# Normalisation steps moved from GpSimd to VectorE in a two-layer transformer tower

## Chip, cores and metric

One core of a Trainium2 chip runs the whole program in one launch. The metric is the device time in microseconds (us), from launch to end. TensorE, VectorE, ScalarE, GpSimd and SyncE each work through their own instruction list in order and meet at semaphores.

## What is computed

For 16 items of 1024 tokens with 64 channels: token embedding by a real Fourier transform of patches and one matmul, then two layers of attention and feed-forward, each on a normalised input and added to the residual. Cut to what matters:

```python
def _layernorm(x, axis=-1, eps=1e-05):
    m = jnp.mean(x, axis=axis, keepdims=True)
    v = jnp.var(x, axis=axis, keepdims=True)
    return (x - m) / jnp.sqrt(v + eps)

h = _L0_tok_ref(x, L0_tok_W)
h = h + _L0_attn_ref(_layernorm(h, axis=-1), ...)   # 8 heads of 8, with a relative bias
h = h + _L0_ffn_ref(_layernorm(h, axis=-1), ...)    # routed residual layers
h = h + _L1_attn_ref(_layernorm(h, axis=-1), ...)   # 8 heads of 8
h = h + _L1_ffn_ref(_layernorm(h, axis=-1), ...)    # 8 experts, top 2 by a gate
return h
```

There are four normalisations per item, 64 in all, each of a tile of 128 partitions by 8 token groups by 64 channels in f32.

## The kernel before

The attention of one layer of one item is 128 tiles: 4 super-tiles of 32, each with 4 heads. For every tile TensorE makes scores in natural order (`nat`, L837), VectorE takes their row maximum (`tile_max`, L1257), TensorE makes the scores again in transposed order with the maxima as extra rows (`st`, L857), ScalarE takes the exponential (`prob`, L1061), and TensorE multiplies with the values (`acc`, L871, once per four tiles). `nat` runs 46 tiles (SUPER + LEAD) ahead of `st`. It has three PSUM banks in a ring, `st` has two. A `nat` matmul waits on `nat_free` until VectorE has read the bank three uses back.

After the last `nat` of a super-tile VectorE joins its maxima (`neg_max`, L1264). GpSimd splits the result into three bf16 parts (`split_max`, L1417 to L1423, four short steps, each waiting for the one before). TensorE turns the parts with one matmul into a bank of the same ring (L820), VectorE copies them out (L1248), and SyncE writes them by DMA into the extra rows. In tiles counted modulo 32, `neg_max` and the split are issued in tile 17, the turning matmul and the copy in tile 23.

The rest of the model is "side work": stages written by hand into slots of the tile loop (`side_schedule`). A *pair* is 256 tiles, layer 0 of one item and layer 1 of another. There are 15 pairs, a first and a last phase of 128 tiles each, and a serial part at the start and at the end. On TensorE the side stages of a slot are issued ahead of its tile. On VectorE and GpSimd they come behind that slot's maximum or split. `side_parts` cuts a stage into parts, which `put` sets two tiles apart (`every=2`). A stage of one part stands in one slot.

A normalisation is the stages LN1 and LN2, each of one part, and TR, which transposes the result on TensorE (L714). VectorE makes the sum (L1162) in LN1 and the sum of squares (L1165) in LN2. All between is GpSimd's: in LN1 mean (L1342), subtraction (L1345) and square (L1347), in LN2 variance (L1351), power -0.5 (L1354) and product (L1356). The semaphore `ln_d` counts VectorE's two steps, `ln_p` GpSimd's six. In a full pair the stages stand in these slots (LN1, LN2, TR): "m" 16, 22, 30; "0" 105, 111, 119; "a" 144, 150, 158; "1" 180, 186, 194. In the middle part of pair 0 and of pair 14 (`short_middle_of`) they are four tiles apart and TR follows six tiles behind LN2. In slots 150 and 151, behind LN2 "a", GpSimd also has the additions HO1 (L1387) and BO (L1391) on tiles of 128x512.

Of the kernel before, what the change touches and what calls it, by code (L numbers as in the profile page):

```python
# [25 lines left out]
ALU = mybir.AluOpType  # L26
ACT = mybir.ActivationFunctionType
AX = mybir.AxisListType
# [63 lines left out]
def side_parts(stages):  # L92

    for name, b, *more in stages:
        n = {"RL": 8 * PARTS, "SCR": 1 + PARTS}.get(name, max(len(SIDE_BANKS.get(name, ())), 1))
        for k in range(n):
            yield (name, b, k, k == n - 1, *more)
# [211 lines left out]
def tower_kernel(nc, x, w_dft, dft, const, onehot, qk_w, v_w, pw, qk_scale, wi, routed, shared, wo, bo,  # L309
                 table, route, wg, w1, b2, w2, out):  # L310
    with ExitStack() as ctx:
# [765 lines left out]
        def _(eng):  # L1077
# [62 lines left out]

            def side_stage(stage, n):
                name, b, k, is_last, *more = stage
                if name == "ZK":
# [8 lines left out]
                elif name == "LN1":  # L1152
                    src = {"0": h0n, "a": h0c, "1": h1n, "m": h1c}[more[0]]
                    k = n["LN1"]
                    eng.wait_ge(ln_p, at(6 * k))
                    if more[0] == "0":
                        eng.wait_ge(h0n_ready, at(b + 1))
                    elif more[0] == "1":
                        eng.wait_ge(h1n_ready, at(b + 1))
                    else:  # L1160
                        eng.wait_ge(hres, at(n["PROJ"]))
                    eng.tensor_reduce(ln_s[:, 0, :], src[:, :, :], AX.X, ALU.add).then_inc(ln_d, 1)  # L1162
                elif name == "LN2":
                    eng.wait_ge(ln_p, at(6 * n["LN2"] + 3))
                    eng.tensor_reduce(ln_s[:, 2, :], sq[:, :, :], AX.X, ALU.add).then_inc(ln_d, 1)  # L1165
# [134 lines left out]
        def _(eng):  # L1300
# [3 lines left out]
            def alone(_):  # L1304

                eng.sem_inc(pool_passed, 1)
# [22 lines left out]
            def wide(col):  # L1329
                return ln_s[:, col, :].unsqueeze(2).to_broadcast([P, JT, 64])  # L1330

            def side_stage(stage, n):
                name, b, _, is_last, *more = stage
                if not is_last:
                    return
                if name == "LN1":
                    src = {"0": h0n, "a": h0c, "1": h1n, "m": h1c}[more[0]]
                    k6 = 6 * n["LN1"]
                    alone(eng.wait_ge(ln_d, at(2 * n["LN1"] + 1)))
                    alone(eng.wait_ge(xt_ready, at(n["LN1"])))  # L1340
                    alone(eng.wait_ge(gate_d, at(6 * n["RANK"])))
                    eng.tensor_scalar(ln_s[:, 1, :], ln_s[:, 0, :], 1.0 / 64, 0.0, ALU.mult, ALU.add)\  # L1342
                        .then_inc(ln_p, 1)
                    alone(eng.wait_ge(ln_p, at(k6 + 1)))
# [171 lines left out]
```

## Time and profile before

| what | value |
|---|---|
| time, median of 3 runs | 4210.63 us (4209.2 to 4213.39) |
| time of the profiled execution | 4208.61 us |
| its span, first to last instruction | 4206.8 us |
| TensorE busy, mean granted clock | 3919.8 us (93%), 0.983 |
| VectorE busy | 2902.9 us (69%) |
| ScalarE busy | 2727.7 us (65%) |
| GpSimd busy | 859.5 us (20%) |
| chain that ended last, by engine | PE 67%, ACT 10%, DVE 8%, issue 7%, POOL 3% |

In rows of the profile PE is TensorE, PEld its weight load, DVE VectorE, ACT ScalarE, POOL GpSimd and SP SyncE. L1257 is line 1257 of the kernel. Matmuls are pipelined, so a busy TensorE is not one at its peak. A timeline row holds start and duration in us, then what ran. In brackets stands the engine's idle time just ahead of it and what ended it. Consecutive instructions of one kind are merged into one row (x4), and neighbours on VectorE overlap in their tails.

### The profile page before, as it was taken

The numbers are of one execution on the slowest core, as the hardware profiler recorded it, in microseconds if no ns is written. First come the engines' busy times: TensorE is split into PE (matmuls) and PEld (weight loads), VectorE is DVE, ScalarE is ACT, GpSimd is POOL, SyncE is SP. The second block draws the span as 40 slices with busy tenths as digits, with TensorE's granted clock in tenths as the row PEclk, the third lists the DMA queues.
The fourth block names the chain that finished last, engine by engine and source line by source line (L and its number), as shares of the span: only waits on it lengthen the run. The fifth ranks groups of instructions, "written<-read, shape, count | busy, mean of one in ns | idle before, by whom it ended". The sixth has DMA issues, their size and how long they took to land.

```text
span 4206.8 us, 62368 instructions
## 1 busy us (share of the span) xinstructions
PE 3919.8 (93%) x21509; PEld 1301.6 (31%) x21509; DVE 2902.9 (69%) x4956; ACT 2727.7 (65%) x4896; POOL 859.5 (20%) x1263
## 2 busy tenths in 40 slices
PE   6988999999999999999999999999999999999896
PEld 3223323232332323323232332323323233332222
DVE  4866857677675766857677775766857677676661
ACT  0656767667676666767667676666767667676564
POOL 4122212121211312212121211312212121211211
PEclk7999999999999999999999999999999999999998
DMA  5113201212121122201212121122201211111100
GB/s 103 37 31 57 40 20 32 53 37 42 32 41 36 31 42 49 42 19 31 53 37 41 32 41 36 31 41 49 42 19 31 52 38 42 32 31 26 30 2 6
DMA packets 119068, 156.37 MB, mean 37 GB/s; under 512 B 24847, under 2 KB 66575, under 8 KB 118717
## 3 DMA queue, kind: packets, MB, share of 16 engines
q1 hardware_dynamic: 118753, 152.38, 17.7%
q8 instruction: 172, 2.82, 0.3%
q14 instruction: 143, 1.17, 0.1%
HBM read 120.01 MB, written 29.36 MB: 36 GB/s over the span
## 4 chain that ended last, share of the span: by engine, by line
PE 67%; ACT 10%; DVE 8%; issue 7%; POOL 3%; DMA 1%; SPq 1%; POOLq 0%; ACTq 0%; DVEq 0%
PE acc L871 17%; PE st L857 17%; PE nat L837 16%; DVE tile_max L1257 5%; PE side L802 3%; PE side L699 2%; ACT hidden L1032 2%; ACT prob L1061 2%; PE side L676 2%; PE side L788 2%; PE side L756 1%; ACT hidden L977 1%; DVE ln_s L1162 1%; POOL centred L1345 1%; PE side L721 1%
## 5 line engine op out<-in xcount | busy, mean ns | idle before, releaser
L1257 DVE TENSOR_REDUCE tile_max<-nat 128x1 f32<-128x512 f32 x4096 | 2598.2, 684 | 1140.3 <-PE nat L837 1120.4
L1061 ACT ACTIVATE prob<-st 128x512 f32<-128x512 f32 x4096 | 2297.6, 596 | 1332.4 <-PE st L857 1279.3
L857 PE MATMUL st<-q_rows,k_rows 99*128 99x512 bf16 x4096 | 1570.9, 384 | 71.6 <-ACT prob L1061 55.4
L837 PE MATMUL nat<-k_rows,q_rows 96*128 96x512 bf16 x4096 | 1447.5, 385 | 56.2 <-DVE tile_max L1257 40.5
L871 PE MATMUL acc<-prob,v_padded 128*32 128x512 f32 x8192 | 1095.5, 607 | 1.0 <-ACT prob L1061 1.0
L857 PEld LDWEIGHTS st<-q_rows,k_rows 99*128 99x128 bf16 x4096 | 397.9, 97 | 1316.8 <-ACT prob L1061 1035.9
L837 PEld LDWEIGHTS nat<-k_rows,q_rows 96*128 96x128 bf16 x4096 | 401.4, 98 | 595.5 <-DVE tile_max L1257 348.3
L1417 POOL TENSOR_SCALAR max_parts<-neg_max 128x16 bf16<-128x16 f32 x128 | 26.3, 206 | 1664.7 <-DVE neg_max L1264 1204.5
L871 PEld LDWEIGHTS acc<-prob,v_padded 128*32 128x32 f32 x8192 | 161.4, 108 | 338.3 <-issue 278.1
L1342 POOL TENSOR_SCALAR ln_s<-ln_s 128x8 f32<-128x8 f32 x64 | 13.0, 203 | 974.0 <-DVE ln_s L1162 974.0
L802 PE MATMUL side<-hidden,w 128*64 128x512 f32 x512 | 136.5, 616 | 0.0
L699 PE MATMUL side<-x_rows,w_patch 128*128 128x512 f32 x248 | 119.8, 628 | 9.2 <-DMA x_rows<-in_x 9.2
L1354 POOL TENSOR_TENSOR ln_s<-ln_s,const 128x8 f32<-128x8 f32 x64 | 105.6, 1650 | 12.1 <-POOL ln_s L1351 12.1
L788 PE MATMUL side<-ln_rows,w 64*128 64x512 f32 x256 | 74.0, 656 | 32.1 <-ACT hidden L1032 30.8
L1032 ACT ACTIVATE hidden<-side,b 128x512 f32<-128x512 f32 x128 | 81.0, 684 | 13.8 <-PE side L790 13.6
L1032 ACT ACTIVATE hidden<-st,b 128x512 f32<-128x512 f32 x128 | 81.0, 686 | 1.1 <-PE st L790 1.1
L788 PE MATMUL st<-ln_rows,w 64*128 64x512 f32 x256 | 71.2, 634 | 0.5 <-ACT hidden L1032 0.5
L1362 POOL TENSOR_SCALAR hidden<-hidden 128x1024 bf16<-128x1024 f32 x32 | 33.6, 1050 | 183.7 <-ACT hidden L977 183.7
L1364 POOL TENSOR_TENSOR hidden<-hidden 128x1024 f32<-128x1024 f32 x32 | 68.2, 2132 | 6.2 <-POOL hidden L1362 6.2
L1368 POOL TENSOR_TENSOR hidden<-hidden 128x1024 bf16<-128x1024 f32 x32 | 68.2, 2132 | 5.9 <-POOL hidden L1366 3.5
L1356 POOL TENSOR_TENSOR centred<-centred,ln_s 128x512 f32<-128x512 f32 x64 | 66.7, 1043 | 11.4 <-POOL ln_s L1354 11.4
L1347 POOL TENSOR_TENSOR squares<-centred 128x512 f32<-128x512 f32 x64 | 66.7, 1042 | 11.7 <-POOL centred L1345 11.7
(129 smaller groups left out, 2106.7 us busy)
## 6 DMA issues: line engine op xcount, KB each, us to landing
q_rows<-q_scratch SPq DMA_DIRECT2D x576, 64.0 KB
k_rows<-k_scratch SPq DMA_DIRECT2D x192, 192.0 KB
x_rows<-in_x SPq DMA_DIRECT2D x62, 512.0 KB, 6.8
q_scratch<-hidden SPq DMA_DIRECT2D x32, 384.0 KB
k_scratch<-hidden SPq DMA_DIRECT2D x96, 128.0 KB
group_weights<-in_routed SPq DMA_DIRECT2D x64, 129.0 KB, 2.2
q_rows<-max_rows SPq DMA_DIRECT2D x512, 3.0 KB
out_h<-out_rows SPq DMA_DIRECT2D x16, 256.0 KB, 2.1
```

Source lines behind the costliest of these rows:

```text
L676: mm = eng.matmul(both[par][:, j * cols:j * cols + cols], rows[half, j * P:j * P + P], w[half, :], start=(j == 0), stop=True, skip_group_c ...
L699: mm = eng.matmul(bk[:, :], Wf[:, j, :, :].rearrange("p a o -> p (a o)"), xv[:, :, j, :], start=(j == 0), stop=(j == 3))
L788: eng.matmul(both[par][:, :], W1[half, e, :], XT[half, :], start=True, stop=False)
L802: mm = eng.matmul(SIDE[1][half, :], w, m, start=(e < 0), stop=(e == E - 1), skip_group_check=True)
L837: eng.matmul(NAT[place % len(NAT)][:, :], QA[u][0:K_NAT, h, c:c + P], KA[u][0:K_NAT, h, kh * 512:kh * 512 + 512], start=True, stop=True)\
L857: eng.matmul(ST[n % 2][:, :], KA[u][0:K_ALL, h, t * P:t * P + P], QA[u][0:K_ALL, h, half * 512:half * 512 + 512], start=True, stop=True)\
L871: mm = eng.matmul(ACC[32 * hh:32 * hh + 32, :], VZ[buffer_of(a, b)][:, t, HEADS * g + hh, :], prob[:, (first_tile + hh) % TILES, :], start ...
L1032: eng.activation(HE[:, e, par * 512:par * 512 + 512], both[par][:, :], ACT.Gelu, bias=b1[:, e:e + 1]).then_inc(he_ready, 1)
L1061: eng.activation(prob[:, n % TILES, :], ST[n % 2][:, :], ACT.Exp).then_inc(exp_done, 1)
L1257: eng.tensor_reduce(mx[:, q % 2, j // 8, j % 8 // 2, j % 2:j % 2 + 1], NAT[place % len(NAT)][:, :], AX.X, ALU.max).then_inc(nat_free, 1)
L1354: eng.tensor_tensor(ln_s[:, 4, :], ln_s[:, 3, :], half_pow, ALU.pow).then_inc(ln_p, 1)
L1364: eng.tensor_tensor(QF[:, :], QF[:, :], PT[:, 0, :], ALU.subtract).then_inc(split_p, 1)
```

## The change

LN1 and LN2 get three parts each, so that a normalisation has six, in slots two tiles apart (LN2 starts six tiles behind LN1, four in the short middle parts). VectorE does sum and mean in the first part, the subtraction in the second, the square in the third, sum of squares and variance in the fourth, nothing in the fifth, and the product in the sixth. GpSimd keeps the power, issued in the slot of the fourth part. VectorE now waits for its own steps through `ln_d` and `ln_p`, for the transposed rows of the normalisation before (`xt_ready`) and the gate (`gate_d`) ahead of the subtraction, and for GpSimd's power ahead of the product. The arithmetic is the same.

```diff
@@ -92,7 +92,7 @@
 def side_parts(stages):
 
     for name, b, *more in stages:
-        n = {"RL": 8 * PARTS, "SCR": 1 + PARTS}.get(name, max(len(SIDE_BANKS.get(name, ())), 1))
+        n = {"RL": 8 * PARTS, "SCR": 1 + PARTS, "LN1": 3, "LN2": 3}.get(name, max(len(SIDE_BANKS.get(name, ())), 1))
         for k in range(n):
             yield (name, b, k, k == n - 1, *more)
 
@@ -1138,8 +1138,12 @@
                 for par in range(2):
                     eng.wait_ge(side_free[par], at(n[f"bank{par}"] + 1))
 
+            def wide(col):
+                return ln_s[:, col, :].unsqueeze(2).to_broadcast([P, JT, 64])
+
             def side_stage(stage, n):
                 name, b, k, is_last, *more = stage
+                part = k
                 if name == "ZK":
                     eng.wait_ge(st_ready, ATTN if b == 1 else ATTN * (2 * B - 2))
                     eng.memset(KA[b][64:K_MAX, :, :], 0.0).then_inc(keys_clear, 1)
@@ -1151,18 +1155,38 @@
                     eng.sem_inc(h0n_ready, 1)
                 elif name == "LN1":
                     src = {"0": h0n, "a": h0c, "1": h1n, "m": h1c}[more[0]]
-                    k = n["LN1"]
-                    eng.wait_ge(ln_p, at(6 * k))
-                    if more[0] == "0":
-                        eng.wait_ge(h0n_ready, at(b + 1))
-                    elif more[0] == "1":
-                        eng.wait_ge(h1n_ready, at(b + 1))
+                    k6 = 6 * n["LN1"]
+                    if part == 0:
+                        eng.wait_ge(ln_p, k6)
+                        if more[0] == "0":
+                            eng.wait_ge(h0n_ready, at(b + 1))
+                        elif more[0] == "1":
+                            eng.wait_ge(h1n_ready, at(b + 1))
+                        else:
+                            eng.wait_ge(hres, at(n["PROJ"]))
+                        eng.tensor_reduce(ln_s[:, 0, :], src[:, :, :], AX.X, ALU.add).then_inc(ln_d, 1)
+                        eng.wait_ge(ln_d, 2 * n["LN1"] + 1)
+                        eng.tensor_scalar(ln_s[:, 1, :], ln_s[:, 0, :], 1.0 / 64, 0.0, ALU.mult, ALU.add)\
+                            .then_inc(ln_p, 1)
+                    elif part == 1:
+                        eng.wait_ge(xt_ready, at(n["LN1"]))
+                        eng.wait_ge(gate_d, at(6 * n["RANK"]))
+                        eng.wait_ge(ln_p, k6 + 1)
+                        eng.tensor_tensor(xc[:, :, :], src[:, :, :], wide(1), ALU.subtract).then_inc(ln_p, 1)
                     else:
-                        eng.wait_ge(hres, at(n["PROJ"]))
-                    eng.tensor_reduce(ln_s[:, 0, :], src[:, :, :], AX.X, ALU.add).then_inc(ln_d, 1)
+                        eng.wait_ge(ln_p, k6 + 2)
+                        eng.tensor_tensor(sq[:, :, :], xc[:, :, :], xc[:, :, :], ALU.mult).then_inc(ln_p, 1)
                 elif name == "LN2":
-                    eng.wait_ge(ln_p, at(6 * n["LN2"] + 3))
-                    eng.tensor_reduce(ln_s[:, 2, :], sq[:, :, :], AX.X, ALU.add).then_inc(ln_d, 1)
+                    k6 = 6 * n["LN2"]
+                    if part == 0:
+                        eng.wait_ge(ln_p, k6 + 3)
+                        eng.tensor_reduce(ln_s[:, 2, :], sq[:, :, :], AX.X, ALU.add).then_inc(ln_d, 1)
+                        eng.wait_ge(ln_d, 2 * n["LN2"] + 2)
+                        eng.tensor_scalar(ln_s[:, 3, :], ln_s[:, 2, :], 1.0 / 64, EPS, ALU.mult, ALU.add)\
+                            .then_inc(ln_p, 1)
+                    elif part == 2:
+                        eng.wait_ge(ln_p, k6 + 5)
+                        eng.tensor_tensor(xc[:, :, :], xc[:, :, :], wide(4), ALU.mult).then_inc(ln_p, 1)
                 elif name == "QV":
                     eng.wait_ge(vc_done, at(n["QV"]))
                     for par in range(2):
@@ -1326,35 +1350,14 @@
             eng.wait_ge(s_pool, SET_POOL)
             eng.wait_ge(s_dma, N_SET[s_dma])
 
-            def wide(col):
-                return ln_s[:, col, :].unsqueeze(2).to_broadcast([P, JT, 64])
-
             def side_stage(stage, n):
-                name, b, _, is_last, *more = stage
+                name, b, k, is_last, *more = stage
+                if name == "LN2" and k == 0:
+                    alone(eng.wait_ge(ln_p, 6 * n["LN2"] + 4))
+                    eng.tensor_tensor(ln_s[:, 4, :], ln_s[:, 3, :], half_pow, ALU.pow).then_inc(ln_p, 1)
                 if not is_last:
                     return
-                if name == "LN1":
-                    src = {"0": h0n, "a": h0c, "1": h1n, "m": h1c}[more[0]]
-                    k6 = 6 * n["LN1"]
-                    alone(eng.wait_ge(ln_d, at(2 * n["LN1"] + 1)))
-                    alone(eng.wait_ge(xt_ready, at(n["LN1"])))
-                    alone(eng.wait_ge(gate_d, at(6 * n["RANK"])))
-                    eng.tensor_scalar(ln_s[:, 1, :], ln_s[:, 0, :], 1.0 / 64, 0.0, ALU.mult, ALU.add)\
-                        .then_inc(ln_p, 1)
-                    alone(eng.wait_ge(ln_p, at(k6 + 1)))
-                    eng.tensor_tensor(xc[:, :, :], src[:, :, :], wide(1), ALU.subtract).then_inc(ln_p, 1)
-                    alone(eng.wait_ge(ln_p, at(k6 + 2)))
-                    eng.tensor_tensor(sq[:, :, :], xc[:, :, :], xc[:, :, :], ALU.mult).then_inc(ln_p, 1)
-                elif name == "LN2":
-                    k6 = 6 * n["LN2"]
-                    alone(eng.wait_ge(ln_d, at(2 * n["LN2"] + 2)))
-                    eng.tensor_scalar(ln_s[:, 3, :], ln_s[:, 2, :], 1.0 / 64, EPS, ALU.mult, ALU.add)\
-                        .then_inc(ln_p, 1)
-                    alone(eng.wait_ge(ln_p, at(k6 + 4)))
-                    eng.tensor_tensor(ln_s[:, 4, :], ln_s[:, 3, :], half_pow, ALU.pow).then_inc(ln_p, 1)
-                    alone(eng.wait_ge(ln_p, at(k6 + 5)))
-                    eng.tensor_tensor(xc[:, :, :], xc[:, :, :], wide(4), ALU.mult).then_inc(ln_p, 1)
-                elif name == "QK":
+                if name == "QK":
                     q = n["QK"]
                     for par in range(2):
                         alone(eng.wait_ge(side_free[par], at(n[f"bank{par}"] + 1)))
```

## Rows read from the trace of the kernel before

**Rows 1.** The page, part 1: busy us (share of the span) xinstructions, by engine.

```profile
PE 3919.8 (93%) x21509; PEld 1301.6 (31%) x21509; DVE 2902.9 (69%) x4956; ACT 2727.7 (65%) x4896; POOL 859.5 (20%) x1263
```

**Rows 2.** Who waited for whom, TensorE: us in total, times, longest us.

```profile
PE nat L837 <- DVE tile_max L1257: 40.5, 114, 3.3
PE nat L820 <- POOL max_parts L1423: 36.3, 47, 3.9
```

**Rows 3.** Timeline of VectorE in a stretch without side work.

```profile
2229.66 2.48 DVE L1257 TENSOR_REDUCE tile_max<-nat 128x1 f32<-128x512 f32 x4 [0.45 <-PE nat L837]
2232.59 2.48 DVE L1257 TENSOR_REDUCE tile_max<-nat 128x1 f32<-128x512 f32 x4 [0.45 <-PE nat L837]
```

**Rows 4.** Timeline of TensorE, the same: fourth matmul, next group's first.

```profile
2230.41 0.39 PE L837 MATMUL nat<-k_rows,q_rows 96*128 96x512 bf16 x1
...
2232.17 0.38 PE L837 MATMUL nat<-k_rows,q_rows 96*128 96x512 bf16 x1
```

**Rows 5.** Timeline of VectorE at a normalisation "m".

```profile
2015.69 0.19 DVE L1264 TENSOR_REDUCE neg_max<-tile_max 128x16 f32<-128x32 f32 x1
2015.79 2.48 DVE L1257 TENSOR_REDUCE tile_max<-nat 128x1 f32<-128x512 f32 x4
2018.71 0.69 DVE L1257 TENSOR_REDUCE tile_max<-nat 128x1 f32<-128x512 f32 x1 [0.44 <-PE nat L837]
...
2019.91 0.27 DVE L1248 CAST max_rows<-nat 48x128 bf16<-48x128 f32 x1
```

**Rows 6.** Timeline of TensorE, the same stretch.

```profile
2019.53 0.24 PE L820 MATMUL nat<-ident_b,max_parts 128*48 128x128 bf16 x1 [0.86 <-POOL max_parts L1423]
...
2020.58 0.38 PE L837 MATMUL nat<-k_rows,q_rows 96*128 96x512 bf16 x1
...
2022.34 0.38 PE L837 MATMUL nat<-k_rows,q_rows 96*128 96x512 bf16 x1
```

**Rows 7.** Timeline of GpSimd, the same stretch: the split begins.

```profile
2018.06 0.20 POOL L1417 TENSOR_SCALAR max_parts<-neg_max 128x16 bf16<-128x16 f32 x1
```

**Rows 8.** Groups by line, GpSimd: count, busy us, mean ns, idle before.

```profile
L1354 POOL TENSOR_TENSOR ln_s<-ln_s,const 128x8 f32<-128x8 f32 x64 | 105.6, 1650 | 12.1 <-POOL ln_s L1351 12.1
...
L1356 POOL TENSOR_TENSOR centred<-centred,ln_s 128x512 f32<-128x512 f32 x64 | 66.7, 1043 | 11.4 <-POOL ln_s L1354 11.4
...
L1391 POOL TENSOR_TENSOR h0c<-h0c,b_out 128x512 f32<-128x512 f32 x16 | 20.3, 1269 | 0.0
```

**Rows 9.** Timeline at a normalisation "0", VectorE and TensorE.

```profile
2123.45 1.29 DVE L1257 TENSOR_REDUCE tile_max<-nat 128x1 f32<-128x512 f32 x2 [0.45 <-PE nat L837]
...
2130.36 0.24 PE L820 MATMUL nat<-ident_b,max_parts 128*48 128x128 bf16 x1 [0.37 <-POOL max_parts L1423]
```

**Rows 10.** Groups by line and form, VectorE: both operands in SBUF.

```profile
L1218 DVE TENSOR_TENSOR centred<-gate_scores 128x512 f32<-128x512 f32 x16 | 11.1, 691 | 2.1
```

**Rows 11.** Timeline of VectorE: a step and one that depends on it.

```profile
2005.59 0.35 DVE L1180 RECIPROCAL reciprocals<-side 128x32 f32<-128x32 f32 x1
2005.97 0.43 DVE L1183 TENSOR_TENSOR squares<-side,reciprocals 128x256 f32<-128x256 f32 x1
```

**Rows 12.** Timeline of VectorE at a normalisation "1".

```profile
2196.07 0.69 DVE L1257 TENSOR_REDUCE tile_max<-nat 128x1 f32<-128x512 f32 x1 [0.69 <-PE nat L837]
```

**Rows 13.** Instructions of L1404: duration ns min/median/max, first and last start us.

```profile
L1404 POOL TENSOR_TENSOR centred<-centred,const x16: 1544/1547/1549, 516.1 to 4170.9; 128x512 f32<-128x512 f32 x16
L1404 POOL TENSOR_TENSOR squares<-squares,const x16: 1257/1273/1282, 517.6 to 4172.4; 128x512 f32<-128x512 f32 x16
```

**Rows 14.** Timeline of TensorE in the serial part at the end.

```profile
4165.73 1.09 PE L714 MATMUL side<-const,centred 128*128 128x128 f32 x4 [9.25 <-POOL centred L1356]
```

## The prediction

> **What bounds the kernel now.** I read the busy shares first. TensorE is busy 93% of the span and VectorE 69% [rows 1], so at first sight VectorE has 30% to give away. That share is an average, and what counts is where VectorE has its idle time. So I went on to the waits of TensorE [rows 2] and then to the timeline, first of a stretch without side work [rows 3, 4], then of a stretch with a normalisation [rows 5 to 7].
>
> The stretch without side work repeats every four tiles, in 2.93 us (the reductions start at 2229.66 and again at 2232.59) [rows 3]. In it VectorE takes four maxima, 0.60 us from start to start (2.48 us for four, of which the last one's tail overlaps), and idles 0.45 us; next to the 2.39 us of four starts the group has 0.53 us to spare. That idle time stands in one place only: in front of the group's first maximum. Its end, 2229.66 + 0.68 = 2230.34, releases the bank for the group's fourth `nat` matmul, which starts at 2230.41 [rows 3, 4], 0.06 us later. So VectorE already sits on TensorE's path there. If it comes late to the first maximum of a group, the fourth `nat` moves by as much, and with it the scores, the values matmuls and the next group (fourth `nat` to next first: 2230.41 to 2232.17, 1.76 us). In short: **of VectorE work put into a group of four tiles, 0.53 us are free and the rest is paid by TensorE**. An idle share of 30% says nothing of this.
>
> The second thing on TensorE's path is GpSimd: 47 times the matmul that turns the maxima (L820) waited for the split of the maxima (L1423), 36.3 us together [rows 2]. In the timeline the cause is visible. The negated maximum is ready at 2015.69 + 0.19 = 2015.88 [rows 5], but GpSimd begins the split at 2018.06 [rows 7], since it works through the subtraction and the square of a normalisation first, 1.04 us each (as the product L1356 of the same size) [rows 8]. The matmul waits 0.86 us [rows 6].
>
> **What goes.** GpSimd loses five of six operations of each of 64 normalisations and keeps the power, 1.65 us [rows 8]. With subtraction and square gone the split can start just after 2015.88 and needs 1.4 us (four short steps), so it is done at about 2017.4, ahead of the matmul's turn (2019.53 - 0.86 = 2018.67). The wait of 0.86 us goes in the schedule's normalisations "m" (tile 16) and "a" (tile 144), and the one of 0.37 us in "0" (tile 105) [rows 9], where GpSimd's last multiplication stood in front of the split. Normalisation "1" (tile 180) has no split behind it and gains nothing.
>
> **What comes onto VectorE.** A subtraction or multiplication of 128x512 f32 from SBUF takes 0.69 us there (L1218) [rows 10], and 0.60 us from start to start, as a maximum does. The two small scalings wait for the reduction in front of them to end. A dependent step starts 0.03 us after the end (reciprocal 2005.59 + 0.35, product at 2005.97) [rows 11], and the operation behind a small one starts 0.10 us after it (neg_max at 2015.69, next maximum at 2015.79) [rows 5]. So reduction plus scaling takes 0.68 + 0.03 + 0.10 = 0.81 us in place of 0.60: 0.21 us more, twice. Per normalisation that is 0.21 + 0.60 + 0.60 + 0.21 + 0.60 = 2.22 us, of which 1.62 us come in the eight tiles up to the second reduction and 0.60 us four tiles later, in a group that has 0.53 us to spare. I take that last step at nothing in all four kinds. Uncovered it would be 0.07 to 0.6 us. It needs the power: 0.2 us to reach GpSimd, 1.65 us for the power, against 2.39 us of four maxima, so it should find its value ready. If it did not, the maxima queued behind it on VectorE would wait, and TensorE with them.
>
> The sum for **"m"**: 1.62 us are added ahead of the turned maxima's copy (L1248, 2019.91). The idle 0.44 us of VectorE ahead of tile 22 and 0.05 us of rounding and overlap absorb a part, so the copy moves by 1.13 us. It releases the bank of the `nat` at 2020.58, which has 2020.58 - 2020.18 - 0.06 = 0.34 us of slack [rows 5, 6]. So this `nat`, and the group start at 2022.34 behind it, move by 0.79 us. The removed wait of 0.86 us is inside this: it is gone, and TensorE waits for VectorE in its place. **"a"** has the same phase to super-tiles (tile 144 is 128 + 16): 0.79 us. **"0"**: 1.62 less the idle 0.45 us [rows 9] is a shift of 1.14 us at the fourth `nat` of the group behind; the removed 0.37 us comes off: 0.77 us. **"1"**: 1.62 less the idle 0.69 us [rows 12] is 0.90 us, with nothing removed.
>
> The shared access of VectorE and GpSimd to SBUF comes on top. The mask multiplication L1404 takes 1547 ns on `centred`, while VectorE still works on its own two-operand comparison, and 1273 ns on `squares` [rows 13]: GpSimd is held 0.27 us, about as long as the two overlap. No row shows VectorE held, so its bounds are 0 and the whole of the GpSimd operation it meets. The subtraction of "m" and "a" falls into the split (steps of 0.2 us): 0.14 us, 29 times, 4 us. The last multiplication of "a" meets the two additions queued behind the power (1269 ns, L1391) [rows 8]. It can wait 0 to 1.3 us, in a stretch with some slack. I take 0.3 us, 14 times, 4 us.
>
> From the schedule I count 15 "m", 14 "a", 14 "0" and 14 "1". That is 15 x 0.79 + 14 x 0.79 + 14 x 0.77 + 14 x 0.90 = 46 us, and with 8 us for SBUF 54 us.
>
> The serial ones: at the end of the program TensorE waits 9.25 us for a whole normalisation [rows 14]. There each large step falls from 1.04 + 0.18 us to 0.69 + 0.03 us, and the reduction no longer hands over to GpSimd for a scaling; three large steps give 1.5 us, the two scalings 0.7 us: 2.2 us less, and as much for the first item at the start. The second item's normalisation gives 1.4 us back: VectorE used to go on to its maxima while GpSimd took the power and the product, now it waits for the power and multiplies. The four normalisations of the two short middle parts (pair 0 and pair 14), packed two to four tiles apart, I take at 0, with bounds of -2 and +2 us each: GpSimd's latency falls, but the last product now queues behind VectorE's maxima.
>
> Sum: 54 - 4.4 + 1.4 = 51 us on the profiled execution's 4208.6 us (span 4206.8 us, 1.8 us around it): about 4259.5 us. The median of the runs lies 2 us above the profiled one, and the schedule by hand rounds each wait up. I forecast **4259 us**, 1.15% slower.
>
> A rule of the Trainium skill is weighed here. The page "SBUF — State Buffer", section Who interferes with whom, says that a VectorE instruction with two SBUF inputs and a GpSimd instruction that reads SBUF exclude each other, and that the one issued second waits for the whole of the first. The longer L1404 agrees, in the direction in which GpSimd is the second. All three new large steps have two SBUF inputs. By the rule at its hardest, "a" would wait for both additions; the time for that is the second rival's.
>
> **The rivals.**
> 1. *The new VectorE work is hidden* in its idle 31% [rows 1], and what is left is GpSimd's relief. Then the 36.3 us of waits go [rows 2], and 3 us in the serial parts: 4210 - 39 = 4171 us, faster. For it speaks that the pieces are spread two tiles apart, and each is hardly larger than one group's spare 0.53 us. Against it, two or three pieces fall into one group, and the 0.06 us at each fourth `nat` [rows 3, 4] and the 40.5 us that `nat` already waits for VectorE [rows 2]. It decides if the added work per group stays below 0.53 us; in tiles 18 to 21 of "m" I count 1.2 us. Chance 0.07.
> 2. *VectorE is held at SBUF by GpSimd.* In "a" the last product waits for the two additions, 1.3 us and not 0.3: 14 us more, and in the short middle parts 2 us each on the dense ones: 4259 + 14 + 4 = 4277 us. It decides from the point where GpSimd's queued additions follow each other without letting VectorE in. Chance 0.09.
> 3. *The two sides cancel.* If TensorE, released from the split, gets far enough ahead that about half the lateness of VectorE is absorbed, "m", "a" and "0" come to nothing, "1" keeps 0.45 us (14 times, 6 us), and the serial parts give 3 us: 4210 + 6 - 3 = 4213 us, which can't be told from no change. For it speaks that TensorE's wait for the split already hid lateness of VectorE; against it that the tile after the wait had only 0.34 us of slack [rows 5, 6]. Chance 0.08.
>
> **How the numbers follow.** Forecast 0.76 (4235 to 4275 by its own bounds), rivals 0.07, 0.09 and 0.08. A measurement of this kernel can tell about 0.2% (8 us) from no change. Faster 0.07, same 0.08, slower 0.85. The range leaves out rivals 1 and 3 and reaches over rival 2: 4228 to 4283 us.
>
> **What would show it.** GpSimd's busy time falls by about 64 x (3 x 1.04 + 2 x 0.2) = 225 us and VectorE's rises by 120 to 140 us. L820 waits for L1423 in only a few places, where it did in 47. `nat` L837 waits for VectorE some 55 to 90 us more than 40.5 us. At the end of the program the wait of TensorE is about 7 us. A pair of 256 tiles becomes 3 to 4 us longer, all of it in the four stretches named; in a quiet stretch the group stays at 2.93 us. I am wrong if pairs get shorter, if large steps on VectorE start closer than 0.6 us or take far over 0.7 us (held at SBUF), or if VectorE waits for the power in the loop.

## The result and the profile after

The changed kernel takes 4256.83 us (median, 4251.51 to 4263.59) against 4209.91 us before in the same set of runs: ratio 1.0114, 95% interval 1.0101 to 1.0126, 47 us slower. The profiled execution took 4251.5 us, 42.9 us more than the profiled one before. The forecast was 4259 us. In the changed kernel VectorE's lines behind the normalisation lie 24 further on (the maximum is L1281, the copy of the turned maxima L1272), and GpSimd's split is L1420 to L1426.

The page of the changed kernel, busy time by engine, and the chain that ended last, by engine. They answer to [rows 1].

```profile
PE 3944.7 (93%) x21509; PEld 1291.6 (30%) x21509; DVE 3043.1 (72%) x5276; ACT 2734.6 (64%) x4896; POOL 650.4 (15%) x943
...
PE 66%; DVE 15%; ACT 9%; issue 5%; DMA 1%; SPq 1%; POOL 0%; ACTq 0%; DVEq 0%; POOLq 0%
```

VectorE is 140 us busier and GpSimd 209 us less. In the chain VectorE goes from 8% to 15%, and GpSimd from 3% to 0%: the work has moved onto the path.

Who waited for whom on TensorE, to be read against [rows 2].

```profile
PE nat L837 <- DVE tile_max L1281: 78.3, 205, 5.1
...
PE side L714 <- DVE centred L1189: 23.2, 19, 7.4
PE nat L837 <- DVE max_rows L1272: 13.7, 43, 0.4
...
PE nat L820 <- POOL max_parts L1426: 3.9, 1, 3.9
```

The turning matmul L820 waited for the split 47 times, now once. `nat` waits for VectorE in its place, for maxima (78.3 us) and, as a new entry, for the copy of the turned maxima (13.7 us): 92.0 us, where it was 40.5 us. These 51.5 us more, less the 32.4 us that L820 no longer waits, are 19 us, and the kernel became 43 us longer. The idle times of TensorE understate what a wait costs, as the rows of "m" below show.

Timeline of VectorE at the same normalisation "m" as in [rows 5]: start, duration, line, what. L1167 is the sum, L1169 the mean, L1175 the subtraction, L1178 the square, L1183 and L1185 sum of squares and variance, L1189 the product.

```profile
2036.27 0.68 DVE L1167 TENSOR_REDUCE ln_s<-h1c 128x8 f32<-128x512 f32 x1
2036.98 0.17 DVE L1169 TENSOR_SCALAR ln_s<-ln_s 128x8 f32<-128x8 f32 x1
2037.06 0.68 DVE L1281 TENSOR_REDUCE tile_max<-nat 128x1 f32<-128x512 f32 x1
...
2038.48 0.68 DVE L1175 TENSOR_TENSOR centred<-h1c,ln_s 128x512 f32<-128x512 f32 x1
2039.08 1.28 DVE L1281 TENSOR_REDUCE tile_max<-nat 128x1 f32<-128x512 f32 x2
2040.27 0.68 DVE L1178 TENSOR_TENSOR squares<-centred 128x512 f32<-128x512 f32 x1
2040.87 1.28 DVE L1281 TENSOR_REDUCE tile_max<-nat 128x1 f32<-128x512 f32 x2
2042.07 0.67 DVE L1183 TENSOR_REDUCE ln_s<-squares 128x8 f32<-128x512 f32 x1
2042.78 0.17 DVE L1185 TENSOR_SCALAR ln_s<-ln_s 128x8 f32<-128x8 f32 x1
2042.86 0.28 DVE L1272 CAST max_rows<-nat 48x128 bf16<-48x128 f32 x1
2043.07 1.87 DVE L1281 TENSOR_REDUCE tile_max<-nat 128x1 f32<-128x512 f32 x3
2045.38 0.69 DVE L1281 TENSOR_REDUCE tile_max<-nat 128x1 f32<-128x512 f32 x1 [0.45 <-PE nat L837]
2045.99 0.68 DVE L1189 TENSOR_TENSOR centred<-centred,ln_s 128x512 f32<-128x512 f32 x1
```

From 2036.27 to 2043.07 VectorE has no gap. The idle time of [rows 5], 0.44 us ahead of tile 22, is used up. Sum to mean to next maximum takes 0.79 us (2036.27 to 2037.06), a large step 0.60 us. Only at 2045.38 does it wait again, and the product behind that lies in a group that has room.

TensorE in the same stretch, to be read against [rows 6].

```profile
2038.62 0.39 PE L837 MATMUL nat<-k_rows,q_rows 96*128 96x512 bf16 x1 [0.21 <-DVE tile_max L1281]
...
2040.69 0.24 PE L820 MATMUL nat<-ident_b,max_parts 128*48 128x128 bf16 x1
...
2041.61 0.39 PE L837 MATMUL nat<-k_rows,q_rows 96*128 96x512 bf16 x1 [0.36 <-DVE tile_max L1281]
2042.21 0.39 PE L837 MATMUL nat<-k_rows,q_rows 96*128 96x512 bf16 x1 [0.21 <-DVE tile_max L1281]
...
2043.20 0.39 PE L837 MATMUL nat<-k_rows,q_rows 96*128 96x512 bf16 x1 [0.38 <-DVE max_rows L1272]
...
2044.96 0.38 PE L837 MATMUL nat<-k_rows,q_rows 96*128 96x512 bf16 x1
```

The turning matmul (2040.69) no longer waits. The four `nat` around it wait 0.21, 0.36, 0.21 and 0.38 us for VectorE. That is 1.16 us of idle time, and before it was 0.19 us ahead of one `nat` and 0.86 us ahead of L820, 1.05 us; yet the stretch became 0.73 us longer. A matmul is drawn 0.38 us long, and the next one starts 0.22 us behind it when nothing is waited for (2042.21, then an `st` at 2042.43), so of each wait about 0.16 us stays hidden under the one ahead. Four short waits lose more than two. GpSimd in the same stretch:

```profile
2038.26 0.20 POOL L1420 TENSOR_SCALAR max_parts<-neg_max 128x16 bf16<-128x16 f32 x1 [14.88 <-PE nat L837]
2038.64 0.59 POOL L1422 TENSOR_TENSOR max_residue<-neg_max,max_parts 128x16 f32<-128x16 f32 x1 [0.18 <-POOL max_parts L1420]
```

The second step of the split takes 0.59 us and not 0.22 us. It overlaps the subtraction (2038.48 to 2039.16), which takes its usual 0.68 us. So GpSimd is the one that is held, and nobody waits for it. In "0" the same befalls the third step, 0.65 us and not 0.20 us.

In "a" it is the other way round. From the timeline of the changed kernel there, GpSimd and VectorE, then TensorE's transposition:

```profile
2188.33 1.27 POOL L1390 TENSOR_TENSOR h1c<-h1n,b_proj 128x512 f32<-128x512 f32 x1
...
2189.56 1.27 POOL L1394 TENSOR_TENSOR h0c<-h0c,b_out 128x512 f32<-128x512 f32 x1
2189.58 1.80 DVE L1189 TENSOR_TENSOR centred<-centred,ln_s 128x512 f32<-128x512 f32 x1
2191.30 3.67 DVE L1281 TENSOR_REDUCE tile_max<-nat 128x1 f32<-128x512 f32 x6
...
2191.68 0.63 PE L714 MATMUL side<-const,centred 128*128 128x128 f32 x4 [0.36 <-DVE centred L1189]
...
2193.77 1.13 PE L747 MATMUL side<-ln_rows,w_in 64*128 64x512 f32 x4
```

The product was due at 2189.58, when GpSimd had just begun the second addition. It takes 1.80 us in all 14 full pairs (1.09 and 1.11 us in the two short middle parts) and 0.68 us in "m", "0" and "1". TensorE pays 0.36 us of the 1.12 us, as a wait for the product itself. The six maxima behind the product run without a gap, and TensorE waits only 0.05 us for them, since its own side matmuls (0.63 and 1.13 us) make these groups longer.

In the serial parts, TensorE's transposition at the end, to be read against [rows 14]:

```profile
4210.13 1.09 PE L714 MATMUL side<-const,centred 128*128 128x128 f32 x4 [7.27 <-DVE centred L1189]
```

And VectorE at the start, the second item's sum and the first maximum behind its product:

```profile
83.03 0.69 DVE L1167 TENSOR_REDUCE ln_s<-h0n 128x8 f32<-128x512 f32 x1 [0.22 <-DVEq L1155]
...
88.27 0.69 DVE L1189 TENSOR_TENSOR centred<-centred,ln_s 128x512 f32<-128x512 f32 x1 [1.87 <-POOL ln_s L1357]
88.88 3.07 DVE L1281 TENSOR_REDUCE tile_max<-nat 128x1 f32<-128x512 f32 x5
```

The product waits 1.87 us for GpSimd's power, and the maxima behind it with it.

**Where the 3.5 us of a pair lie.** A tile is placed by the start of its exponential (L1061). A pair is the time from tile 0 of one to tile 0 of the next, cut into stretches of eight tiles; each number is the median of the pairs 1 to 13, and the last row adds up these medians. Only these stretches move by more than 0.02 us, apart from the one at tile 88, which lies between 5.95 and 6.19 us in all kernels, whatever the edit (0.17 us of the last row's 3.48 us). It is shortest in the kernel before, so any pair compared with that one carries up to 0.24 us of it:

| tiles | before | after | later | split cleared | best |
|---|---|---|---|---|---|
| 16 to 31 ("m") | 14.20 | 14.93 | +0.73 | 13.85 | 13.57 |
| 104 to 119 ("0") | 14.64 | 15.26 | +0.62 | 14.20 | 14.20 |
| 144 to 159 ("a") | 14.20 | 15.33 | +1.13 | 13.85 | 13.57 |
| 176 to 199 ("1") | 22.52 | 23.33 | +0.81 | 22.52 | 22.52 |
| all 256 | 252.30 | 255.78 | +3.48 | 251.24 | 250.71 |

Every other stretch is the same to 0.02 us, and in quiet groups VectorE shows the 0.45 us gap of [rows 3] unchanged. (The last two columns are the experiments `e4_split_clear` and `e9_best`.)

### The profile page after: what moved, and what is told of

Same layout as the page of the kernel before. It is cut to its first block, busy times and chain, and to the rows that moved or that the text cites. A ratio compares the mean times of both kernels' runs of the same rounds, so it can differ in the third digit from the quotient of the medians.

```text
span 4249.7 us, 61984 instructions
## 1 busy us (share of the span) xinstructions
PE 3944.7 (93%) x21509; PEld 1291.6 (30%) x21509; DVE 3043.1 (72%) x5276; ACT 2734.6 (64%) x4896; POOL 650.4 (15%) x943
## 4 chain that ended last, share of the span: by engine, by line
PE 66%; DVE 15%; ACT 9%; issue 5%; DMA 1%; SPq 1%; POOL 0%; ACTq 0%; DVEq 0%; POOLq 0%
PE acc L871 17%; PE st L857 17%; PE nat L837 15%; DVE tile_max L1281 9%; PE side L802 3%; ACT hidden L1032 2%; PE side L699 2%; ACT prob L1061 2%; PE side L676 2%; PE side L788 2%; PE side L756 1%; ACT hidden L977 1%; DVE centred L1175 1%; DMA q_rows<-max_rows 1%; PE side L721 1%
## 5 line engine op out<-in xcount | busy, mean ns | idle before, releaser
L1281 DVE TENSOR_REDUCE tile_max<-nat 128x1 f32<-128x512 f32 x4096 | 2601.7, 683 | 1058.5 <-PE nat L837 1036.9
L1061 ACT ACTIVATE prob<-st 128x512 f32<-128x512 f32 x4096 | 2305.2, 596 | 1373.5 <-PE st L857 1320.4
L837 PE MATMUL nat<-k_rows,q_rows 96*128 96x512 bf16 x4096 | 1465.1, 386 | 106.2 <-DVE tile_max L1281 78.3
L1420 POOL TENSOR_SCALAR max_parts<-neg_max 128x16 bf16<-128x16 f32 x128 | 26.6, 208 | 2151.9 <-DVE neg_max L1288 1251.1
L699 PEld LDWEIGHTS side<-x_rows,w_patch 128*128 128x128 f32 x248 | 49.3, 202 | 61.1 <-issue 48.8
L756 PE MATMUL side<-hidden,group_weights 128*128 128x256 f32 x256 | 66.0, 380 | 1.8 <-ACTq L996 1.8
L1189 DVE TENSOR_TENSOR centred<-centred,ln_s 128x512 f32<-128x512 f32 x64 | 60.1, 939 | 5.8 <-POOL ln_s L1357 5.8
```

The source lines that it names most:

```text
L699: mm = eng.matmul(bk[:, :], Wf[:, j, :, :].rearrange("p a o -> p (a o)"), xv[:, :, j, :], start=(j == 0), stop=(j == 3))
L756: mm = eng.matmul(bk[:, c:c + 256], WC[:, g, ll, 0:HID], HE[:, ll, g * 256:g * 256 + 256], start=(g % 2 == 0), stop=True, skip_group_check ...
L837: eng.matmul(NAT[place % len(NAT)][:, :], QA[u][0:K_NAT, h, c:c + P], KA[u][0:K_NAT, h, kh * 512:kh * 512 + 512], start=True, stop=True)\
L1061: eng.activation(prob[:, n % TILES, :], ST[n % 2][:, :], ACT.Exp).then_inc(exp_done, 1)
L1281: eng.tensor_reduce(mx[:, q % 2, j // 8, j % 8 // 2, j % 2:j % 2 + 1], NAT[place % len(NAT)][:, :], AX.X, ALU.max).then_inc(nat_free, 1)
```

## The experiments

The work theory is that of the prediction: VectorE's added work beyond what its group of four tiles has to spare is paid by TensorE. Its rivals are the handshake theory (the new waits cost, not the work) and the SBUF theory (the mutual exclusion of VectorE and GpSimd costs). Pairs below are medians by the same reading, before 252.30 us, after 255.78 us. The expectations quote 252.45 and 255.90 us, which are means.

### Small steps, all waits kept

```diff
+                    w = slice(0, JT if n["LN1"] < 2 else 1)
...
-                        eng.tensor_tensor(xc[:, :, :], src[:, :, :], wide(1), ALU.subtract).then_inc(ln_p, 1)
+                        eng.tensor_tensor(xc[:, w, :], src[:, w, :], wide(1)[:, w, :], ALU.subtract).then_inc(ln_p, 1)
```

and the same for square and product.

> The changed kernel with every wait, part and slot kept, but subtraction, square and product work on one of eight token groups (64 elements a partition, not 512) from the third normalisation on; seven eighths of each normalisation are left out. Work theory: what costs is VectorE's added work beyond 0.53 us per group of four tiles. The work ahead of the second reduction falls from 1.62 to about 0.7 us, inside what VectorE has to spare there, and GpSimd's relief is left alone: a full pair of 256 tiles goes from 255.9 to about 250.7 us (before: 252.45), the run to about 4178 us. Handshake theory: what costs are the new waits of VectorE on its own steps and on GpSimd's power: the pair stays at 255.5 or more, the run near 4250 us. SBUF theory: what costs is that VectorE and GpSimd exclude each other: short steps are hardly held either, so this run can't tell it from the first (the run with later additions does).

Measured: 4204.69 us, ratio to before 0.9993 (0.9983 to 1.0002), pair 252.94 us. The handshake theory falls as the main cause: with every wait in place 2.84 of the 3.48 us are gone. But the work theory's number is missed as well, by 2.2 us a pair. VectorE in "m" of this run,

```profile
2012.66 0.69 DVE L1283 TENSOR_REDUCE tile_max<-nat 128x1 f32<-128x512 f32 x1 [0.18 <-PE nat L837]
2013.27 0.68 DVE L1185 TENSOR_REDUCE ln_s<-squares 128x8 f32<-128x512 f32 x1
2013.98 0.17 DVE L1187 TENSOR_SCALAR ln_s<-ln_s 128x8 f32<-128x8 f32 x1
2014.06 0.28 DVE L1274 CAST max_rows<-nat 48x128 bf16<-48x128 f32 x1
```

and TensorE:

```profile
2012.56 0.24 PE L820 MATMUL nat<-ident_b,max_parts 128*48 128x128 bf16 x1
...
2014.40 0.39 PE L837 MATMUL nat<-k_rows,q_rows 96*128 96x512 bf16 x1 [0.38 <-DVE max_rows L1274]
```

VectorE is on time here (it idles 0.18 us ahead of 2012.66). Still the last `nat` of the group waits 0.38 us, for the copy of the turned maxima. Ahead of that copy stand, in one group, the maximum of tile 22, the second reduction and the scaling behind it. So two things were mis-sized: what the two scalings cost, and what GpSimd's relief is worth. The next runs take them one by one.

### The split cleared by three slots, GpSimd keeps all

```diff
-        put(16, "LN1", r - 1, "m")
+        put(14, "LN1", r - 1, "m")
...
-        put(111, "LN2", r + 2, "0")
+        put(110, "LN2", r + 2, "0")
```

and LN1 of "a" from 144 to 142.

> The kernel before, all five steps on GpSimd, with three slots moved: LN1 of 'm' from 16 to 14 and of 'a' from 144 to 142, LN2 of '0' from 111 to 110, so that GpSimd is through with the normalisation's steps when the maxima are to be split. Work theory with the relief valued by itself: the waits of the turning matmul L820 for L1423 (0.86, 0.86 and 0.37 us a pair) go and nothing is paid for it: the pair 252.45 - 2.1 = 250.4 us, the run about 4178 us, faster than both kernels. If GpSimd's part of the split was covered by other waits anyway, the pair stays within 0.5 us of 252.45 us.

Measured: 4190.61 us, ratio 0.9962 (0.9947 to 0.9976), pair 251.24 us: 1.06 us less and not 2.1. L820's waits are gone all the same, but for 4 of the 47. TensorE in "m":

```profile
2011.38 0.24 PE L820 MATMUL nat<-ident_b,max_parts 128*48 128x128 bf16 x1
...
2013.02 0.39 PE L837 MATMUL nat<-k_rows,q_rows 96*128 96x512 bf16 x1 [0.18 <-DVE max_rows L1248]
```

The matmul comes without a wait and the `nat` behind it waits 0.18 us for the copy. "m" and "a" gain 0.35 us each, which is the slack of 0.34 us that the prediction had read off [rows 5, 6], and "0" gains 0.44 us. A wait of 0.86 us was worth 0.35 us, since VectorE was late right behind it. The edit moves VectorE's sum to another group too; TensorE's one wait for a maximum ahead of the turning matmul is 0.19 us in both kernels, so the gain does not come from there.

### The two scalings alone

```diff
                     eng.tensor_reduce(ln_s[:, 0, :], src[:, :, :], AX.X, ALU.add).then_inc(ln_d, 1)
+                    eng.wait_ge(ln_d, 2 * n["LN1"] + 1)
+                    eng.tensor_scalar(ln_s[:, 1, :], ln_s[:, 0, :], 1.0 / 64, 0.0, ALU.mult, ALU.add)\
+                        .then_inc(ln_p, 1)
```

in the kernel before, and the same for the variance; GpSimd's two go.

> The kernel before with only the two small scalings (128x8) of each normalisation on VectorE, each behind a wait for its own reduction; subtraction, square, power and product stay on GpSimd. Work theory: 0.21 us each where the group has no room; the second one of 'm' and 'a' is covered by the 0.34 us of slack under the split's wait, so a full pair goes from 252.45 to 253.5 to 254.1 us. Work by operand size alone (8 elements are nothing): the pair stays at 252.5 us. Handshake theory in its strong form (waits make most of the 3.45 us): 255 us or more.

Measured: pair 253.02 us (one time, 4209.74 us), +0.72 us and not +1.1 to +1.7. That is the pair of the small steps (252.94 us) to 0.1 us, and the four stretches agree to 0.01 us, although subtraction, square and product are GpSimd's here. So in the first experiment the short steps cost nothing, and the scalings with their waits are all that was left. Of the +0.72 us, 0.23 us are the stretch at tile 88, which no edit explains; the four stretches give +0.50 us. Set against the cleared split each of them is 0.40 to 0.41 us longer ("m" and "a" 14.27, "0" 14.60, "1" 22.92 us): two scalings of about 0.2 us, at full price. Against the kernel before, the relief comes off, since GpSimd has one short step less ahead of the split: L820's waits fall from 36.3 to 15.7 us. That part was not in the expectation.

### The product returned, and the product alone

```diff
+                    alone(eng.wait_ge(ln_p, 6 * n["LN2"] + 5))
+                    eng.tensor_tensor(xc[:, :, :], xc[:, :, :],
+                                      ln_s[:, 4, :].unsqueeze(2).to_broadcast([P, JT, 64]), ALU.mult)\
+                        .then_inc(ln_p, 1)
```

on GpSimd behind the power, in the changed kernel.

> The changed kernel with the product returned to GpSimd behind the power, four steps of LN1 and the two scalings still VectorE's. Work theory: the product costs VectorE nothing in 'm', '0' and '1', so only the 0.40 us of the held product in 'a' go; in '0' the product stands in front of the split again and brings back up to 0.37 us of the turning matmul's wait, mostly hidden now: the pair at 255.5 to 255.9 us. If each large step on VectorE costs alike, the pair falls by a third of 2.9 us, to about 254.9 us.

Measured: pair 255.40 us (one time, 4244.0 us). "m", "0" and "1" stay to 0.02 us, "a" gives back 0.40 us: the product on VectorE is free where it is not held. The rest follows by difference: subtraction and square, together with all else of the first four parts, 255.40 - 253.02 = 2.38 us of the 3.48 us. No run moved these two alone.

The counterpart moves the product alone, in the kernel before:

> The kernel before with one step moved: the last product alone is VectorE's, four tiles behind the second reduction; GpSimd keeps the other five. Work theory: the product lies in a group with 0.53 us to spare and costs nothing; the wait of the turned maxima in '0' (0.37 us) goes; in 'a' the product is held by the two additions, 0.4 us. A full pair stays at 252.4 to 252.5 us, the run at 4205 to 4212 us, and L1189's counterpart takes about 1.8 us in 'a' and 0.68 us elsewhere. Handshake theory: the wait for the power is what VectorE can't afford, four times a pair: the pair is 1 us longer or more.

Measured: 4200.37 us, ratio 0.9979 (0.9969 to 0.9989), pair 252.06 us. It is faster than before, where the expectation had it level. "0" gains 0.45 us by the split's earlier start. In "a" the product takes 0.68 us in 13 of 14 pairs and not 1.8 us. VectorE and GpSimd in one of the 13:

```profile
1908.39 0.68 DVE L1168 TENSOR_TENSOR centred<-centred,ln_s 128x512 f32<-128x512 f32 x1
1908.45 1.77 POOL L1396 TENSOR_TENSOR h0c<-h0c,b_out 128x512 f32<-128x512 f32 x1
```

VectorE is not late here and starts 0.06 us ahead of the second addition, which is held in its turn (1.77 us and not 1.27 us). In the remaining pair the product comes second and takes 1.59 us. In the changed kernel the addition was ahead by 0.02 us (2189.56 and 2189.58), so which of the two is held hangs on little. The handshake theory's extra 1 us is not there.

### The additions behind "a"

```diff
-        put(150, "HO1", r)
+        put(160, "HO1", r)
```

and BO eight tiles later.

> The changed kernel with GpSimd's two additions of 128x512, which stand behind the power in normalisation 'a', issued some eight tiles later, so that the product finds GpSimd idle. Work theory: only the held product of 'a' (1802 ns, others 680) becomes 680 ns, worth 0.40 us per full pair: 255.9 to 255.5 us, the run 5 to 6 us shorter, about 4250 us. SBUF theory: most of the 3.45 us per pair comes from such holding, so the pair falls to 253.5 us or less and the run to 4225 us or less.

Measured: 4257.22 us, ratio 1.0119 (1.0102 to 1.0135), pair 255.78 us, the product still 1.80 us. The edit did not do what it was made for: GpSimd has no tiles to keep it in step, finds the additions' semaphores long fulfilled and starts them right behind the power. It is inconclusive. The repeat, with the additions five tiles later than in the changed kernel, holds them back by a wait:

```diff
                 elif name == "BO":
+                    alone(eng.wait_ge(ln_p, 6 * n["LN2"]))
```

and the same for HO1.

> The changed kernel with the two additions of 128x512 in normalisation 'a' held back by a wait until VectorE's product is done (a later slot alone did not hold them back, since GpSimd runs ahead as far as its waits let it). Work theory: the product of 'a' falls from 1.80 to 0.68 us and stretch 152 to 160 of the pair from 7.82 to about 7.44 us, the value it has in 'm'; the pair from 255.90 to 255.5 us, the run 5 to 6 us shorter. SBUF theory: the pair falls to 253.5 us or less.

Measured: 4253.25 us, ratio 1.0109 (1.0092 to 1.0126), which the runs alone can't tell from the changed kernel's 1.0114; the trace can: pair 255.39 us, tiles 152 to 159 7.41 us. The product of "a":

```profile
2190.88 0.68 DVE L1189 TENSOR_TENSOR centred<-centred,ln_s 128x512 f32<-128x512 f32 x1
```

The hold cost 0.39 us a pair, and the SBUF theory explains that and no more: a ninth of the 3.48 us.

### Extra work where there is none

```diff
+                    if kind == "pair" and 214 <= n < 254 and n % 4 in (0,):
+                        eng.tensor_tensor(junk[:, n % 2, :].rearrange("p (e n) -> p e n", e=4),
+                                          W1[:, 0:4, :], W1[:, 4:8, :], ALU.add)
```

> The kernel before with one extra VectorE addition of 128x512 f32 (both inputs in SBUF, result unused) in each of ten groups of four tiles per pair, tiles 214 to 253, where there is no side work. Work theory with 0.53 us to spare in a group: 0.60 us is over by 0.07 us, so a quiet group goes from 2.93 to about 3.0 us and the pair from 252.45 to 253.2 us. If the idle share of VectorE (31%) were free time, the pair stays at 252.45 us; if none of it were, it becomes 258.4 us.

With two, `n % 4 in (0, 3)`:

> The same with two extra additions per group of four tiles in the same ten groups. Work theory: 1.20 us against 0.53 us of room, 0.67 us over in each group: a quiet group takes 3.60 us, the pair 252.45 + 6.7 = 259.2 us. If room grew with what is asked (lateness absorbed by the 14 tiles that the maxima run ahead), the pair stays below 255 us.

Measured: pairs of 253.18 and 258.82 us (one time each, 4223.07 and 4307.27 us). VectorE in quiet groups with one extra step a group,

```profile
2236.61 2.47 DVE L1258 TENSOR_REDUCE tile_max<-nat 128x1 f32<-128x512 f32 x4
...
2239.60 2.47 DVE L1258 TENSOR_REDUCE tile_max<-nat 128x1 f32<-128x512 f32 x4
...
2242.60 2.47 DVE L1258 TENSOR_REDUCE tile_max<-nat 128x1 f32<-128x512 f32 x4
```

and with two:

```profile
2276.20 1.87 DVE L1258 TENSOR_REDUCE tile_max<-nat 128x1 f32<-128x512 f32 x3
...
2279.80 1.87 DVE L1258 TENSOR_REDUCE tile_max<-nat 128x1 f32<-128x512 f32 x3
```

The groups start every 2.99 and 3.60 us, against 2.93 us in [rows 3]. That is 2.39 us of maxima plus 0.60 or 1.20 us, without a gap. The price is (work - 0.53 us) per group, and the 31% of idle time buy nothing beyond it. This is the law of the prediction, measured by itself, in groups where TensorE has no side work.

### A version that beats both

```diff
-        put(22, "LN2", r - 1, "m")
+        put(20, "LN2", r - 1, "m")
```

on top of the cleared split, and LN2 of "a" from 150 to 148.

> The kernel before (five steps on GpSimd) with the three slots of the cleared split (LN1 of 'm' 14, of 'a' 142, LN2 of '0' 110) and LN2 of 'm' and 'a' two tiles earlier as well (20 and 148), so that VectorE's second reduction no longer stands between tile 22's maximum and the copy of the turned maxima. Work theory: with the slots of the split alone TensorE still waited 0.18 and 0.08 us for VectorE behind the turning matmul and gained 0.34 us of 0.86 us; now some 0.2 to 0.3 us more in 'm' and in 'a': the pair from 251.39 to 250.8 to 251.0 us, the run 4181 to 4185 us. If the remainder has another cause, the pair stays at 251.4 us.

Measured: 4186.90 us, ratio 0.9948 (0.9934 to 0.9961), pair 250.71 us. TensorE in "m":

```profile
2007.97 0.24 PE L820 MATMUL nat<-ident_b,max_parts 128*48 128x128 bf16 x1
...
2008.37 0.90 PE L837 MATMUL nat<-k_rows,q_rows 96*128 96x512 bf16 x2
...
2009.33 0.38 PE L837 MATMUL nat<-k_rows,q_rows 96*128 96x512 bf16 x1
```

The waits for the split and for the copy are gone. What is left lies inside the row of two, which is 0.90 us long and was 0.60 us in the kernel before: 0.13 us for a maximum. The second reduction now stands ahead of VectorE's idle 0.44 us of [rows 5] and not behind it, and another 0.28 us come off "m" and "a" each. Five changed numbers of the schedule, no work moved: 22 us less than before and 70 us less than the changed kernel.

## Why the prediction came out as it did

**The bound** held, in place and in size, for groups without side work on TensorE. The room of such a group is 0.53 us and lies ahead of its first maximum, which the two runs with extra work measured (2.99 and 3.60 us). It is not the same in every group: by the rule as put, the held product of "a" (1.72 us from its start to the next maximum's) would have cost 1.19 us, and it cost 0.39 us, since TensorE's own side matmuls lengthen the groups behind it.

**What goes.** GpSimd's busy time fell by 209 us and not 225 us: the split's second and third step became longer (223 to 305 and 206 to 253 ns on average, 128 each, 17 us), since VectorE held them in "m", "a" and "0". L820's 47 waits became one. `nat` waits for VectorE 51.5 us more, just short of the 55 to 90 us put. In the sum of "m" the prediction did not credit the removed 0.86 us but worked through the 0.34 us of slack, and the cleared split showed that this is all it was worth there; in "0" it credited 0.37 us, and the cleared split gained 0.44 us.

**What comes.** Starts 0.60 us apart and a scaling at 0.19 us more (0.79 in place of 0.60; forecast 0.21) are confirmed. "m" was forecast at 0.79 + 0.14 us and measured at 0.73 us; "a" at 1.23 and 1.13 us; "0" at 0.77 and 0.62 us; "1" at 0.90 and 0.81 us. The sum per pair was 3.83 us, and the four stretches show 3.29 us. The product costs nothing, as put, where it is not held. Two of the prediction's differences are 0.03 us off as written: 1.62 less 0.45 is 1.17 us ("0", put at 1.14), and 1.62 less 0.69 is 0.93 us ("1", put at 0.90); with them the forecast would be 1 us higher.

**The step that missed** is the first half of the SBUF term: "The subtraction of "m" and "a" falls into the split", with 0.14 us for VectorE. The overlap is there, but it is GpSimd's step that grows (0.59 us) and VectorE's that stays at 0.68 us. It cost nothing, 4 us less than put. The second half was right in kind, and its size came out for another reason than a short hold: in "a" the product is held 1.12 us, near the upper bound of 1.3 us, and costs 0.39 us where 0.3 us was put. A step far over 0.7 us was also one of the prediction's own signs of being wrong, and it did show, in 16 of 64 products. The rule of the Trainium skill's page "SBUF — State Buffer", section Who interferes with whom, is seen in both directions here: 0.37 us on GpSimd's side and 1.12 us on VectorE's, each the second to ask. The prediction read off L1404 that a hold lasts about as long as the two overlap; it is a little less each time, 0.27 us of 0.43 us there, 0.37 of 0.52 and 1.12 of 1.25 us here. The mechanism of rival 2, VectorE held behind the additions, thus happened with 1.12 of its 1.3 us, and a pair paid 0.39 us for it, under a third.

**The serial parts**, from the profiled executions. At the end TensorE's wait for the normalisation fell from 9.25 us to 7.27 us, 2.0 us where 2.2 us was put. The second item's takes 5.85 us from its sum to the first maximum (83.03 to 88.88), where the kernel before took 4.36 us (84.81 to 89.17): 1.5 us, put at 1.4 us. The short middle parts come out at +0.4 us in pair 0 and -0.8 us in pair 14, inside the bounds of -2 and +2 us (pair 0 became 3.0 us longer, of which its "0", "a" and "1" make 2.56 us; pair 14 became 0.1 us shorter with an "m" of 0.73 us). These are single readings in parts that scatter: the run `e2_adds_later`, whose pairs are otherwise those of the changed kernel, has a pair 0 that is 2.4 us shorter and a pair 14 that is 2.9 us longer.

**The sum** of 51 us was 43 us in the profiled executions and 47 us by the medians. The four kinds of normalisation were put at 54 us with their SBUF term and make 47 us by the table; the stretch at tile 88 adds 2 us, which nothing in the prediction covers. The serial parts were put at 3 us less. Here the time to the first exponential fell by 2.8 us and the time behind the last one by 3.2 us, but kernels that start and end as the one before does scatter by 2 us in each of the two, so it stays open whether the 1.4 us of the second item are paid in the end.

**The rivals.** Rival 1, the hidden work, was priced at 4171 us, with the whole 36.3 us of waits as its gain. That price was wrong whatever the outcome: with 43 of the 47 waits gone and no work added the kernel takes 4190.6 us. The same error went into the expectations of `e1_small_steps` and `e4_split_clear`. Rival 3 did not occur.

## What to carry to other kernels

Ask for the idle time of the receiving engine in the group of work where the new step lands, not over the span: here 31% idle were 0.53 us in 2.93 us, in one place, and in such a group each step beyond went onto TensorE at full price. Where TensorE has side work of its own, the group is longer and VectorE has more room. A wait that is removed is worth only the time until the next late event; read the slack of what follows it before crediting it. Before moving work between engines, try moving it in time: three normalisations of a pair shifted by one or two tiles gave 22 us, where the transfer of their steps cost 47 us.

## What the runs showed of the hardware

When VectorE (two SBUF inputs) and GpSimd met at SBUF, whichever started second was held. This did not show as idle time: it showed as a longer busy time of the held instruction. The product took 1.80 us for 0.68 us, the split's step 0.59 us for 0.22 us, the second addition of `e3_product_only` 1.77 us for 1.27 us. The hold was 0.12 to 0.16 us shorter than what was left of the first one (1.12 of 1.25 us, 0.37 of 0.52 us, 0.50 of 0.62 us, 0.27 of 0.43 us). A mean over all normalisations (939 ns) hides that 14 of 64 carry it nearly alone. Independent steps of 512 elements started 0.60 us apart while each lasts 0.68 us. A dependent one started 0.71 us behind its predecessor (2036.27 to 2036.98), so a wait between two VectorE steps cost 0.11 us. And slots did not bind GpSimd: moved eight to ten tiles later, its additions still started as soon as the power was done.
